# GpSimd's setup instructions and its query split in pieces of 128 columns

**Profile.** The page is one execution under the profiler, slowest core; times in us unless marked ns, Lnnn a source line. Parts: engine busy times, 40 slices in busy tenths (PEclk is TensorE's granted clock), DMA queues, the critical chain, the costliest instruction groups (busy, mean ns, idle before and its releaser), DMA issues.

```text
span 370.4 us, 6653 instructions
## 1 busy us (share of the span) xinstructions
PE 358.4 (97%) x2029; PEld 299.8 (81%) x2029; DVE 273.2 (74%) x447; ACT 226.2 (61%) x324; POOL 118.7 (32%) x211
## 2 busy tenths in 40 slices
PE   8979997999999999999999999999999999999994
PEld 6859656888888888888888888888888888888883
DVE  3696886986798779777987796878976987645443
ACT  2685658656765776357656863566667663676610
POOL 6196402141217213605090308032624081003000
PEclk9999999999999999999999999999999999999998
DMA  7823001000012001200110012000210010002000
GB/s 202 197 85 86 4 0 64 0 0 2 1 39 82 2 0 43 78 0 0 38 53 29 0 38 70 10 2 1 59 59 0 22 34 0 0 19 58 0 2 6
DMA packets 16450, 12.84 MB, mean 35 GB/s; under 512 B 8816, under 2 KB 14440, under 8 KB 16432
## 3 DMA queue, kind: packets, MB, share of 16 engines
q1 hardware_dynamic: 15436, 11.48, 11.0%
q10 hardware_dynamic: 996, 1.14, 1.1%
HBM read 10.31 MB, written 0.25 MB: 29 GB/s over the span
## 4 chain that ended last, share of the span: by engine, by line
PE 77%; DMA 9%; issue 5%; POOL 3%; SPq 2%; DVE 2%; ACT 2%; POOLq 0%; DVEq 0%; ACTq 0%
PE sc L1254 30%; PE acc L1254 30%; PE mx L1254 13%; DMA ctx_nat<-in_ctx_dram 4%; DMA rsum_all<-rsum_dram 2%; PE mx L1340 2%; DMA u_norm<-u 2%; SPq L476 2%; DMA rsum_dram<-rsums 1%; POOL cn_lo L576 1%; POOL phi L541 1%; DVE max_part L1030 1%; POOL u L586 1%; ACT p_full L789 0%; POOL x_sb L546 0%
## 5 line engine op out<-in xcount | busy, mean ns | idle before, releaser
L789 ACT ACTIVATE p_full<-sc 125x896 f32<-125x896 f32 x95 | 87.5, 921 | 98.9 <-PE sc L1254 98.7
L1047 DVE TENSOR_TENSOR p_lo<-p_full,p_hi 125x896 fp32r<-125x896 f32 x95 | 105.4, 1109 | 18.7 <-ACT p_hi L794 17.6
L1030 DVE TENSOR_REDUCE max_part<-mx 128x1 f32<-128x500 f32 x147 | 96.0, 672 | 17.7 <-PE mx L1254 15.9
L794 ACT ACTIVATE p_hi<-sc 125x896 fp32r<-125x896 f32 x95 | 86.7, 912 | 0.0
L1254 PE MATMUL acc<-p_hi,cn_hi 125*97 125x448 f32 x192 | 72.6, 378 | 0.0
L1254 PE MATMUL sc<-q_hi,ct_hi 97*125 97x448 f32 x192 | 72.2, 376 | 0.0
L1254 PE MATMUL sc<-q_hi,ct_lo 96*125 96x448 f32 x192 | 70.5, 367 | 0.0
L1254 PE MATMUL acc<-p_lo,cn_hi 125*97 125x448 f32 x192 | 70.2, 365 | 0.0
L1254 PE MATMUL sc<-q_lo,ct_hi 96*125 96x448 f32 x192 | 70.1, 365 | 0.0
L1254 PE MATMUL acc<-p_hi,cn_lo 125*97 125x448 f32 x192 | 70.1, 365 | 0.0
L1254 PE MATMUL mx<-ct_hi,q_hi 96*128 96x500 f32 x153 | 59.5, 392 | 0.7 <-ACT ct_hi L739 0.7
(11 more groups left out here) (238 smaller groups left out, 386.4 us busy)
## 6 DMA issues: line engine op xcount, KB each, us to landing
ctx_nat<-in_ctx_dram SPq DMA_DIRECT2D x8, 562.5 KB
rsum_all<-rsum_dram SPq DMA_DIRECT2D x7, 336.0 KB, 3.1
u_norm<-u SPq DMA_DIRECT2D x14, 56.0 KB, 2.1
wq_nat<-in_L_xattn_Wq_dram ACTq DMA_DIRECT2D x1, 512.0 KB, 5.4
wo_nat<-in_L_xattn_Wo_dram SPq DMA_DIRECT2D x1, 512.0 KB, 8.3
u_norm<-u SPq DMA_DIRECT2D x14, 28.0 KB, 2.0
wk_nat<-in_L_xattn_Wk_dram ACTq DMA_DIRECT2D x1, 384.0 KB, 4.2
wv_nat<-in_L_xattn_Wv_dram SPq DMA_DIRECT2D x1, 384.0 KB, 6.8
```

What stands on the lines that cost most here:

```text
L789: act.activation(p_full[t % 2][:].rearrange("k (s q) -> k s q", s=2), sc[t % 2][0:KP, :, 0:QH], ACT.Exp)
L794: act.activation(p_hi[t % 3][:].rearrange("k (s q) -> k s q", s=2), sc[t % 2][0:KP, :, 0:QH], ACT.Exp).then_inc(phi_ready, 1)
L1030: dve.tensor_reduce(max_part[:, j, c:c + 1], mx[at % 2][:, 0:KC], AX.X, ALU.max).then_inc(mx_freed, 1)
L1047: dve.tensor_tensor(p_lo[t % 3][:], p_full[t % 2][:], p_hi[t % 3][:].bitcast(F32), ALU.subtract).then_inc(plo_ready, 1)
```

**Timings so far.**

| what | value |
|---|---|
| time, median of 3 executions (lowest, highest) | 377.47 us (372.3, 378.94) |
| the profiled execution, its own time | 372.42 us |
| its span; mean granted clock of TensorE | 370.4 us; 0.997 |
| TensorE (PE) busy | 358.4 us, 97% |
| VectorE (DVE) busy | 273.2 us, 74% |
| ScalarE (ACT) busy | 226.2 us, 61% |
| GpSimd (POOL) busy | 118.7 us, 32% |
| chain that ended last: PE, DMA, issue, POOL | 77%, 9%, 5%, 3% |
| of it, POOL cn_lo L576, phi L541, u L586, x_sb L546 | 1%, 1%, 1%, 0% |

**Task.**

```python
x = _layernorm(x + _L0_attn_ref(x, ...))         # 16 heads, FAVOR+ features: phi = exp(xw - max) * base + eps
x = _layernorm(x + _L0_xattn_ref(x, ctx_768, ...))  # 16 heads of 64 against 1500 context rows of width 96
x = _layernorm(x + _L0_ffn_ref(x, ...))          # int weights / 127, silu(gate) * up, hidden 384
# attention: num = phiQ @ (phiK^T V), den = phiQ . sum(phiK) + EPS, (num / den) @ Wo.T + bo
# cross:     softmax(q k^T / 8) v, @ Wo + bo
```

**Change tried.** Three setup operations on [128, 512] or [128, 384] tiles are issued as 4 (or 3) instructions of 128 columns each, and the query split of 896 columns as 7 of 128 in place of 4 of 224. The order of the work, the waits and the signals (now on the last piece) stay as they were. The tile cn_lo of the context split, 96 columns an instruction, is not touched.

```diff
             def keys_eps(j):
                 after(pool, "act", ("exp", (0, j)))
-                done("pool", pool.tensor_scalar(phi[:, 0, j], phi[:, 0, j], SELF_EPS, None, ALU.add), ("eps", j))
+                for g in range(G):
+                    heads = phi[:, 0, j, HG * g:HG * g + HG]
+                    last = pool.tensor_scalar(heads, heads, SELF_EPS, None, ALU.add)
+                done("pool", last, ("eps", j))
 
             def bias_x():
                 pool.wait_ge(bias_landed, 32)
                 pool.wait_ge(x_again, 32)
-                done("pool", pool.tensor_tensor(x_sb[:], x_sb[:], sbo_sb[:].unsqueeze(1).broadcast_to([128, PAIRS, D]),
-                                                ALU.add), "xbias")
+                for j in PR:
+                    last = pool.tensor_tensor(x_sb[:, j], x_sb[:, j], sbo_sb[:], ALU.add)
+                done("pool", last, "xbias")
...
             def ffn_values(i):
                 pool.wait_ge(ffn_landed, 48)
-                done("pool", pool.tensor_scalar(ffn_nat[:, i], ffn_int[:, i], 1.0 / 127.0, None, ALU.mult), ("ffn", i))
+                for c in range(HC):
+                    last = pool.tensor_scalar(ffn_nat[:, i, c], ffn_int[:, i, c], 1.0 / 127.0, None, ALU.mult)
+                done("pool", last, ("ffn", i))
 
             def split_queries(b, par):
...
-                for n in range(4):
-                    cols = slice(Q // 4 * n, Q // 4 * (n + 1))
+                for n in range(7):
+                    cols = slice(Q // 7 * n, Q // 7 * (n + 1))
                     last = pool.tensor_tensor(q_lo[par][:, cols], q_all[:, b, cols], q_hi[par][0:C, cols].bitcast(F32),
                                               ALU.subtract)
```

**Predicted.** TensorE was taken to bound the loop (97% busy), with GpSimd on the setup's chain. About +1.4 us before rstd, with 0.2 us given back for VectorE, made +1.2 us and a forecast of 378.0 us, range 373.0 to 381.5.

**After the run.** Run time went up by 1.5%.

| | before | changed |
|---|---|---|
| median of the comparison, 6 executions each (lowest, highest) | 374.83 us (372.22, 378.94) | 379.66 us (377.17, 381.13) |
| the profiled execution, its time and its span | 372.42 us, 370.4 us | 378.52 us, 376.5 us |
| mean granted clock of TensorE in it | 0.997 | 0.986 |
| GpSimd busy | 118.7 us | 126.5 us |

The ratio is 1.0153, 95% interval 1.0096 to 1.0209: slower by 1.5%, clear of noise; the interval ends just above 2%. The ratio is taken over the fast executions alone, which leaves out those more than 1.5% above the fastest of the same kernel, so it is not the quotient of the two medians.

A forecast was written before the change was run, and what follows sets the result against it.

The forecast's parts named there:

- the sum behind the forecast: Setup: about +1.4 us on the way to rstd, 0.2 us given back for VectorE; +1.2 us, about 0.3%.
- Longer query splits in the loop cost nothing: Loop: GpSimd idles before most query splits, 60.3 us in all, so longer splits there should cost nothing.
- The rival that put the loss there and gave 388 us: Loop: pieces cost 0.96 us whatever their width; half of 21 further pieces' 20 us delays TensorE; chance of slower 0.04.
- GpSimd is itself on the chain in the setup: Setup: bias, context split and two epsilons follow almost without a gap from 18.80 us; TensorE's key-value products wait for them.
- The fixed cost of a further piece: GpSimd setup: 0.1 us fixed from the split; bias +0.35 us, each epsilon about +0.3, each weight conversion +0.2.
- the 0.51 us that GpSimd had idled: Setup, before rstd: GpSimd's idle time, taken off the added piece costs to leave about +1.4 us.
- VectorE gets in after the first piece of the bias and gives back 0.2 us: Setup: VectorE's 32-column shift, 1.21 us beside the whole bias, would get in after its first piece; 0.2 us given back.

**Why the prediction held its range and missed its sum.**

The changed kernel took 379.66 us, within the forecast range of 373.0 to 381.5 and, by the ratio, slower by 1.5%, within 2% of before. But the sum behind the forecast was +1.2 us, and the measured change is 4.8 us between the two medians taken together, some 5.7 us by the ratio of 1.0153, and 6.5 us against the median of 38 later executions of the kernel before. The main cause: pieces made GpSimd late in the setup, where TensorE and the first layer norm wait for it. That alone costs 3.9 us (executions of the changed kernel whose TensorE was given ten filler products and kept its clock took 376.35 us, those of the kernel before that kept it 372.42). The other 3.3 us (379.66 against 376.35) go when TensorE is kept busy, and are put down to its clock, which fell to half after it had stood still for GpSimd. The profiled executions show only part of these 3.3 us: GpSimd waited 1.03 us for the input of the first layer norm's reciprocal root, and the loop started 1.2 us later than with the filler products. Most executions of the changed kernel had a lower mean clock (0.978 to 0.985 in four of six) than the profiled one (0.986), and none of those was traced. The kernel before loses the clock too, in 18 of 38 executions; so its median is 373.15 us, and the medians stand 6.5 us apart and not 7.2.

That the time fell into the range is in good part luck. The forecast of 378.0 us stands on 377.47 us, the median of only three executions of the kernel before, 4.3 us above the median of the 38 later ones; this error and a change forecast some 4 to 5 us too small nearly cancel. The sum as stated would have given 378.7 us on that base, and 374.4 us on the later one.

- "Longer query splits in the loop cost nothing": right as far as the runs can tell. With the split alone in 7 pieces each split was 0.2 to 0.45 us longer, the loop started at the same place, and the ratio was 1.0039, its interval (0.9988 to 1.0090) holding 1. The rival that put the loss there and gave 388 us didn't happen.
- "GpSimd is itself on the chain in the setup, its bias, context split and epsilons one behind the other": right, and the direct loss comes from it. With the epsilon alone in pieces and filler products on TensorE, in an execution that kept the clock, the first reciprocal root came 2.4 us later, straight behind the last weight conversion, and the span ended 2.4 us later.
- The fixed cost of a further piece, the term that was mis-sized. About 0.1 us was taken, from the query split, a two-input subtraction, and carried over to all. For the epsilon it was backed by setting 512 columns (1.54 us) against 384 (1.16 us) and reading hardly anything fixed; but the 384 columns are those of the weight conversion, another operation, so their difference says nothing of the epsilon's fixed cost. The split's own further pieces cost (2.95 - 2.53) / 3 = 0.14 us and the bias's (1.70 - 1.26) / 3 = 0.15. An epsilon in four pieces takes 0.59 us from start to start of a piece, 2.37 in all, against 1.57 from one whole epsilon to the next: 0.27 us for each further piece, 0.8 us for each epsilon where 0.3 was forecast. Two weight conversions grew by 0.7 us together, where 0.4 was forecast. The epsilon's direct cost, measured by itself with the clock kept, is 2.55 us; that of the bias and the weights 0.4, within executions that spread over 1.3 us.
- The first epsilon was left out of the sum. It ended 0.49 us ahead of the bias before; in pieces it ran from 17.06 to 19.39 us (it also began 0.26 us later) and the bias followed at once, at 19.47 instead of 18.80. With the sizes of the changed kernel's trace the same sum gives 0.67 for this shift, 0.44 for the bias, 2.44 for three epsilons and 1.05 for three conversions, less the 0.51 us that GpSimd had idled: 4.1 us, close to the 3.9 us measured, where 1.4 was forecast.
- TensorE's clock wasn't in the sum at all: the larger omission. Before, TensorE waited 0.15 and 0.16 us for the epsilons and ran at full clock throughout 24 to 38 us. In the changed kernel it waited 2.84 us, and the granted clock was 0.50, the lower level of 1.2 GHz, from 28.4 to 35.2 us. With the epsilon alone in pieces waits of 0.91 and 0.95 us came before the same fall. Ten products without use in that wait took 3.1 us off the median of the changed kernel (2.4 by the ratios) and 4.2 off that of the one with the epsilon alone in pieces (3.0 by the ratios). The Trainium skill, "TensorE: Matmul & The Clock Gate", Part 1, says that the throttled state is the default and that activity releases it. The runs agree with the second half: with the epsilon alone in pieces the products brought the clock back in 8 of 10 executions, where none of four had kept it. The first half isn't seen here, as the profiled spans begin at a granted clock of 1.00.
- "VectorE gets in after the first piece of the bias and gives back 0.2 us": it gave nothing back. Its shift of 32 columns, which had taken 1.21 us beside the whole bias, took 0.18 in the changed kernel, because the bias began later (19.47 us) and the shift (19.16) was done before its first piece. The next shift, at 20.59 us, did run beside the pieces and took 0.21 us; beside a whole bias that began at 19.65 us, in the kernel with a memset ahead of each epsilon, it took 0.77. So pieces do let VectorE in. Its next feature came 0.77 us earlier (19.38 against 20.15). TensorE then came sooner to the wait for GpSimd's epsilon and waited longer there. The Trainium skill, "SBUF — State Buffer", section "SBUF: two separate sides", says that a VectorE instruction with two SBUF inputs contends with a GpSimd one that reads SBUF; the shift that ended with the bias (20.11 and 20.06 us) agrees.
- Division or delay? The kernel before with the epsilon whole, and a memset as long as the pieces' extra time ahead of each, took 378.66 us, the one with the epsilon in pieces 379.37: delay, not division, does the harm.
- The spread of the kernel before was taken for noise. It is in large part this clock: 20 executions at a mean clock of 0.994 or more lie within 371.78 and 373.49 us, and all that took longer had lower clocks.

What stays open: in the changed kernel's trace the loop starts 5.1 us late and the span ends 6.1 us late. TensorE waits 0.9 us there for the transfer of u_norm, the normalized result. Of the traces only this one and that of the changed kernel with filler products (0.6 us) list such a wait, the two that have both the setup and the query splits in pieces; the longer splits may have a part in it, and no experiment was made on it. Why a piece of the epsilon costs more than one of the bias was not tried either. Nor is a wait of TensorE shown to be all that makes the clock fall: in the profiled execution with the epsilon alone in pieces it was also at 0.50 from 15.2 to 18.5 us, before the first epsilon began and with TensorE busy from 8 us on. That the longer executions of the kernel before lose the clock in the same stretch of the setup is inferred; the trace of the kernel with bias and weights in pieces shows such a loss, while the profiled execution of the kernel before kept its clock.

**What to carry to other kernels.**

Before dividing an instruction, take the fixed cost from the start-to-start spacing of the same operation on the same engine, and look at who waits: on an engine that others wait for, the pieces were paid nearly in full here (4.1 us by GpSimd's rows, 3.9 measured). A pause of TensorE can have a second price, the half clock behind it, and it can exceed the pause; filler products in a wait of 0.91 us brought 3.0 to 4.2 us here. Where a kernel's times spread, sort them by the mean granted clock before comparing medians, and see whether that separates the times: in the kernel before it did, in the changed kernel with filler products it did not (376.35 and 376.67 us). And take the base of a forecast from more than three executions.

**What the runs showed of the hardware.**

- GpSimd, start to start in the setup: 0.59 us for a TENSOR_SCALAR of 128x128 in place, 1.57 for 128x512; 0.50 for one from int32 of 128x128; 0.42 for a TENSOR_TENSOR of 128x128 or 96x128, 0.63 for 96x224, 0.33 for 125x96. The profile gives 531 ns as the duration of the first, less than its spacing. The Trainium skill, "Perfetto Trace Analysis", section "GPSIMD Engine Instruction", advises to time GpSimd by start-to-start spacing; the trace agrees.
- TensorE was granted 0.50 for 6.8 us in the changed kernel after a wait of 2.84 us, and for some 10 us with the epsilon alone in pieces after two waits of under 1 us each. In the trace of the changed kernel with filler products the clock was down from about 21.6 to 28.5 us instead, after a wait of 2.1 us for ScalarE, and that execution took 376.67 us, hardly more than those that kept it (376.35): a stretch at half clock that early cost little.
- A VectorE addition of two 128x32 tiles lasted 1.21 us where it started beside a GpSimd instruction of 512 columns, 0.21 us beside pieces of 128 columns in the changed kernel (0.29 and 0.48 us in two other traces with these pieces), and 0.18 us where it ran ahead of the first piece.
